# Cross-attention and sequence mixer on eight cores: earlier mask rows, small loads issued by ScalarE, and V and gates of position 0 placed between the attention pieces

## The chip, the cores and the metric

One Trainium2 chip; the kernel runs on all 8 of its cores (two dies, cores 0 to 3 and 4 to 7). Each core takes 64 of the 512 sequence rows of each of four positions; there is no exchange between cores. The metric is device microseconds of the slowest core. Engines are called TensorE (PE in the rows), VectorE (DVE), ScalarE (ACT), GpSimd (POOL) and SyncE (SP).

## The reference

```python
x = x + xattn(layernorm(x), ctx)      # per position l of 4: fp8dq(ln(x)) @ fp8dq(ctx[l]) (+ bias)
x = x + ffn(layernorm(x))             # along the 4 positions, for each of the 512 rows
def _fp8_quant_dequant(x):
    amax = jnp.max(jnp.abs(x)); scale = 448.0 / jnp.maximum(amax, EPS)
    return jnp.clip(x * scale, -448, 448).astype(float8_e4m3fn).astype(float32) / scale
# ffn, D = 512, H = 16 heads, HDK = 16, HDV = 32:
x = silu(x_prev * conv_w[:, 0] + x * conv_w[:, 1])        # x_prev: position before
q, k, v, g = silu(x @ Wq), x @ Wk, x @ Wv, x @ Wg         # q, k turned by position (rotary)
logits = einsum('bhld,hdr->bhlr', v, router_w)            # 2 routes; softmax, argmax, one-hot
norm = 1 / cumsum(onehot)                                 # how often the route was taken up to l
qk = (q * score * norm) . (k * onehot) * HDK**-0.5, causal over the 4 positions
o = layernorm over each head of (qk @ v)
out = (silu(g) * o) @ Wout
```

The scale of the quantization is one maximum over all of the normalized x and one over all of ctx, so every core reads all of x (4 MB) and all of ctx (4 MB).

## The kernel before

Every engine has one hand-written list of work; the order in that list is the order in which the engine works, and semaphores (`wait_ge`) tie the lists together. The own rows of a core are two tiles of 128 rows (tile 0: positions 0 and 1; tile 1: positions 2 and 3), in `X[:, 0]` and `X[:, 1]`.

**Front.** SyncE issues the loads in the order `LOADS`: five pieces of x (x0 and x1 hold 2 tiles, x2 to x4 hold 4), then `small` (identity, mask, routes), then six pieces of ctx, then the weights. For eight chunks of x (two tiles each) ScalarE squares x less its mean (L235) and VectorE takes the maxima (`x_max`, L378). The means come from VectorE's `moments` (L391 to L397) for chunks 0, 1, 4 and from GpSimd's `TREES` (L671, L672, ended by VectorE's `end_tree`, L403) for chunks 3, 5, 6, 7. VectorE reduces ctx in eight halves (`ctx_max`, L384) in between. TensorE spreads the mask's rows over partitions (L739), ScalarE copies them after all squares (L243) into `xm`, and GpSimd adds x (L684) after its trees. The variances of all rows are made at L422. Then follow the maximum of x (L428, TensorE's L745, VectorE's L431 to L433), GpSimd's scale (L687 to L691), the own tiles' rounding, and the maximum of ctx (L451, TensorE's L770, L453 to L456). `keep_warm(n)` (L751) is a run of n 128x128 matmuls whose result isn't used; 48 stand between the two maxima and 24 behind the second.

**Middle.** The product is made in three parts, z, a and c, of the context quantized in three forms: `ctx_z_round` on ScalarE (L257), `ctx_a_round` and `ctx_c_round` on VectorE (L459, L464). `attend((0, 1), ...)` and `attend((2, 3), ...)` (L785) run them for the two tiles. `centre_wv` (L801) makes the V weights centred over each head, which ScalarE copies as eight pieces (`take_wv`, L262). Then for each tile: `add_x1` (L480 to L485), GpSimd's power (L720), `normalise` (L489), four transposes (`turn_x1`, L810), ScalarE's `silu_first` (L270) for position 0, taps (`tap_here`, L278) and VectorE's `convolve` (L502) for the others, `silu_y` (L283).

**End.** `project_qk`, `project_v`, `project_g` (all L819) make 16 matmuls each for each position. ScalarE takes the results (`take_qk` L289, `take_v` L294 to L299, `take_g` L303). VectorE turns q and k (`turn`, L513 to L517), multiplies (`dot`, L525 and L531), and GpSimd compares the routes (`choices`, L703 to L717: `same`, `cnt`). VectorE makes the share and weight of each position (`share_of`, L536, L538), scales the dots by `same` (`pick`, L545), by the weight (first line of `weigh`, L554), and sums the values (L559 to L571). Squares (L307), sums (`head_squares`, L575), GpSimd's power (`head_powers`, L727, L728; the last position's on ScalarE, L311), `gate` (L582), `norm` (L592), `turn_z` (L858), and the output product: `project_rows` for positions 0 and 1 (L869), `project_halves` for 2 and 3 (L883), with a last addition of x1 (L599, L604).

The order on TensorE is quoted here from before, since the change lies in it:

```python
project_qk(0); attend((2, 3), "z"); attend((2, 3), "a"); attend((2, 3), "c")
project_v(0); project_qk(1); turn_x1(1); project_v(1); project_qk(2); project_v(2); project_v(3)
project_qk(3); project_g(0); project_g(1); project_g(2); project_g(3, (0, 1, 2)); turn_z(0); turn_z(1)
```

## Time and profile before

| | |
|---|---|
| median of 3 runs | 89.16 us (88.92 to 89.61) |
| profiled execution | 89.88 us, its span 88.1 us on core 2, the slowest |
| busy share of the span (core 2) | TensorE 63%, VectorE 76%, ScalarE 52%, GpSimd 30% |
| chain of waits | TensorE 45%, VectorE 24%, DMA 20%, SyncE's queue 4%, ScalarE 2%, GpSimd 1% |
| DMA | 13.84 MB, mean 157 GB/s |

By core (us; the clock is TensorE's mean granted clock as a share of 2.4 GHz):

| core | span | clock | start of L451 | start of the last L604 | between | TensorE idle before L770 |
|---|---|---|---|---|---|---|
| 0 | 87.5 | 1.000 | 36.80 | 84.92 | 48.12 | 1.62 |
| 1 | 87.7 | 0.981 | 36.97 | 85.10 | 48.13 | 2.19 |
| 2 | 88.1 | 0.961 | 36.38 | 85.50 | 49.12 | 2.79 |
| 3 | 87.4 | 1.000 | 36.71 | 84.84 | 48.13 | 1.62 |
| 4 | 87.4 | 0.998 | 36.73 | 84.85 | 48.12 | 2.95 |
| 5 | 87.5 | 0.998 | 36.79 | 84.91 | 48.12 | 2.91 |
| 6 | 87.7 | 0.981 | 36.82 | 84.93 | 48.11 | 2.22 |
| 7 | 87.9 | 0.981 | 36.81 | 85.23 | 48.42 | 2.52 |

A busy share is an average over three stages with different limits, so the table by core and the timeline are of more use than the shares: L451 ends the front, and what lies between it and the last addition is the rest of the kernel.

### The profile page before, as it was taken

What the parts mean: (1) busy time and instruction counts of PE and PEld (TensorE: products, weight loads), DVE (VectorE), ACT (ScalarE), POOL (GpSimd) and SP (SyncE); (2) the same over time, 40 slices, a digit from 0 to 9 for tenths busy, and PEclk for the clock granted to TensorE, in tenths of its full rate; (3) what the DMA queues carried; (4) which work ended last, traced back from release to release, by engine and by line L of the source; (5) the groups of instructions that cost most, each with busy time, mean ns of one, the idle gap of its engine ahead of it and who ended that gap; (6) DMA issues with size and microseconds to landing.
All of it is one profiled execution on the core that took longest, in us unless ns stands there. A gap on an engine that the chain in (4) does not pass through costs nothing.

```text
span 88.1 us, 1303 instructions; the slowest of 8 cores (87.4 to 88.1 us)
## 1 busy us (share of the span) xinstructions
PE 55.3 (63%) x439; PEld 35.9 (41%) x439; DVE 67.0 (76%) x139; ACT 45.7 (52%) x110; POOL 26.2 (30%) x40
## 2 busy tenths in 40 slices
PE   0000000392000793399999695999999999999980
PEld 0000000120000792399849461565666666442640
DVE  1073953998999999589957899963999999987330
ACT  6023569696990039069999856026626213493100
POOL 0000054859329076900001100020230796390000
PEclk9999999999999999655899999999999999999999
DMA  2999999799999999799950000022000000000221
GB/s 37 322 145 318 301 283 322 229 248 355 422 346 293 247 361 235 209 377 376 309 175 4 0 0 0 7 57 62 0 0 0 7 0 0 0 0 0 109 70 60
DMA packets 3639, 13.84 MB, mean 157 GB/s; under 512 B 817, under 2 KB 1457, under 8 KB 2481
## 3 DMA queue, kind: packets, MB, share of 16 engines
q1 hardware_dynamic: 3634, 13.77, 50.8%
q8 instruction: 3, 0.05, 0.2%
q14 instruction: 2, 0.02, 0.1%
HBM read 12.98 MB, written 0.52 MB: 153 GB/s over the span
## 4 chain that ended last, share of the span: by engine, by line
PE 45%; DVE 24%; DMA 20%; SPq 4%; ACT 2%; issue 1%; POOL 1%; ACTq 0%
PE bank L819 22%; DMA craw<-in_ctx 20%; DVE cmax L384 10%; PE bank L869 4%; PE bank L785 4%; PE bank L883 4%; DVE xmax L378 4%; PE bank L801 3%; PE bank L751 3%; SPq L169 2%; PE bank L858 2%; DVE ctx_c L464 1%; DVE ctx_a L459 1%; PE bank L810 1%; ACT y L270 1%
## 5 line engine op out<-in xcount | busy, mean ns | idle before, releaser
L235 ACT ACTIVATE squares<-X,nmean 128x512 f32<-128x512 f32 x16 | 11.1, 714 | 7.1 <-DVE nmean L396 6.9
L739 PE MATMUL bank<-mask_row,ones 1*64 1x512 f32 x8 | 3.7, 1066 | 16.7 <-DMA mask_row<-in_mask 16.7
L378 DVE TENSOR_REDUCE xmax<-squares 128x2 f32<-128x1024 f32 x8 | 9.5, 1208 | 0.3 <-ACT squares L235 0.3
L384 DVE TENSOR_REDUCE cmax<-craw 128x1 f32<-128x1024 f32 x8 | 9.4, 1213 | 0.4 <-DMA craw<-in_ctx 0.4
L257 ACT ACTIVATE ctx_z<-craw,sc 128x2048 fp8e4<-128x2048 f32 x4 | 7.9, 2001 | 3.1 <-DVEq L456 3.1
L671 POOL TENSOR_TENSOR tree<-X 128x512 f32<-128x512 f32 x4 | 5.1, 1268 | 14.0 <-DMA X<-in_x 14.0
L391 DVE BATCH_NORM_STATS2 bst<-X 128x6 f32<-128x512 f32 x6 | 3.9, 685 | 5.6 <-DMA X<-in_x 5.6
L739 PEld LDWEIGHTS bank<-mask_row,ones 1*64 1x64 f32 x8 | 0.8, 213 | 17.9 <-issue 17.9
L819 PE MATMUL bank<-Wv,y 128*64 128x264 f32 x64 | 7.7, 388 | 0.0
L819 PE MATMUL bank<-Wqk,y 128*64 128x256 f32 x64 | 7.6, 380 | 0.1
L819 PE MATMUL bank<-Wg,y 128*64 128x256 f32 x64 | 7.3, 381 | 0.0
L720 POOL TENSOR_TENSOR ln<-ln,mhalf 128x1 f32<-128x1 f32 x2 | 1.1, 548 | 20.4 <-DVE ln L485 20.4
L751 PE MATMUL bank<-ident 128*128 128x128 bf16 x72 | 6.9, 284 | 0.0
L751 PEld LDWEIGHTS bank<-ident 128*128 128x128 bf16 x72 | 6.7, 135 | 0.1
L745 PE MATMUL bank<-ident,rmax 128*128 128x128 f32 x2 | 0.8, 486 | 8.7 <-DVE rmax L428 8.7
L728 POOL TENSOR_TENSOR hrstd<-hvar,mhalf 128x16 f32<-128x16 f32 (+1 forms) x2 | 5.7, 2828 | 0.2
L819 PEld LDWEIGHTS bank<-Wqk,y 128*64 128x64 f32 x64 | 4.7, 137 | 2.3 <-issue 0.4
L819 PEld LDWEIGHTS bank<-Wv,y 128*64 128x64 f32 x64 | 4.5, 137 | 2.6 <-issue 0.2
L819 PEld LDWEIGHTS bank<-Wg,y 128*64 128x64 f32 x64 | 4.5, 137 | 2.3 <-issue 0.2
L801 PE MATMUL bank<-centre,Wvt 128*128 128x132 f32 x32 | 5.2, 331 | 0.0
L459 DVE TENSOR_SCALAR ctx_a<-craw,sc 128x2048 fp8e4<-128x2048 f32 x4 | 5.1, 1282 | 0.1
L801 PEld LDWEIGHTS bank<-centre,Wvt 128*128 128x128 f32 x32 | 5.0, 243 | 0.0
(125 smaller groups left out, 118.5 us busy)
## 6 DMA issues: line engine op xcount, KB each, us to landing
X<-in_x SPq DMA_DIRECT2D x3, 1024.0 KB, 13.0
craw<-in_ctx SPq DMA_DIRECT2D x4, 512.0 KB, 20.5
craw<-in_ctx SPq DMA_DIRECT2D x2, 1024.0 KB, 20.6
X<-in_x SPq DMA_DIRECT2D x2, 512.0 KB, 5.1
Wvt<-in_w_v_turned SPq DMA_DIRECT2D x1, 1024.0 KB, 22.0
Wqk<-in_w_qk SPq DMA_DIRECT2D x1, 1024.0 KB, 23.5
Wg<-in_w_g SPq DMA_DIRECT2D x1, 1024.0 KB, 22.6
Wo<-in_w_o SPq DMA_DIRECT2D x1, 1024.0 KB, 23.0
```

Source lines behind the costliest of these rows:

```text
L235: ins = nc.scalar.activation(squares[:, n % 3, i % PARTS, :], X[:, i, :], ACT.Square, bias=nmean[:, i:i + 1], accum_out=None if c in MOMEN ...
L257: nc.scalar.activation(ctx_z[:, l, :], craw[:, l, :], ACT.Identity, scale=sc[:, 0:1], saturate=True).then_inc(s_ctx_z, 1)
L378: nc.vector.tensor_reduce(xmax[:, c * PARTS:(c + 1) * PARTS], squares[:, n % 3, :, :], AX, ALU.max).then_inc(s_xmax, 1)
L384: return nc.vector.tensor_reduce(cmax[:, h:h + 1], craw[:, h // 2, h % 2 * width:(h % 2 + 1) * width], AX, ALU.max, apply_absolute_value=True)
L391: ins = nc.vector.bn_stats(bst[:, i, :], X[:, c * PARTS + i, :])
L459: nc.vector.tensor_scalar(ctx_a[:, l, :], craw[:, l, :], sc[:, 0:1], 0.5, ALU.mult, ALU.mult, saturate=False).then_inc(s_ctx_a, 1)
L671: link(nc.gpsimd.tensor_tensor(here[:, :, :], X[:, at, 0:D // 2], X[:, at, D // 2:], ALU.add))
L728: nc.gpsimd.tensor_tensor(hrstd[:, those, :], hvar[:, those, :], mhalf[:, 0:n * HEADS].rearrange("p (l h) -> p l h", l=n), ALU.pow).then_i ...
L739: ins = nc.tensor.matmul(ps_mask[l // 2][rows(l % 2), :], ones[:, 0:TOK], mask_row[:, l, :], start=True, stop=True)
L751: nc.tensor.matmul(ps_spare[:, 0:P], ident16[:, :], ident16[:, :], start=True, stop=True)
L801: ins = nc.tensor.matmul(ps_wv[u % 4][:, j * BLOCK:(j + 1) * BLOCK], Wv_turned[:, 2 * h + j, k * P:(k + 1) * P], centre[:, 2 * h + j, :], ...
L819: ins = nc.tensor.matmul(ps[rows(h), 0:width], y[:, l // 2, k, rows(l % 2)], w[:, k, h * width:(h + 1) * width], start=k == 0, stop=k == K ...
```

## The change

- **Loads.** `small` goes out of SyncE's list. ScalarE issues mask, identity and routes, in this order, as its first three instructions.
- **Mask rows.** ScalarE copies them after the squares of chunk 0 instead of after all squares and the identity's copy; GpSimd adds x to them ahead of its trees.
- **Warm-up.** `keep_warm(48)` becomes `keep_warm(74)`.
- **VectorE's middle.** `ctx_a_round(2)` is split; its first half goes between `add_x1(0)` and `normalise(0)`.
- **ScalarE's middle.** `take_wv(4)` goes ahead of the Silu table load, `take_wv(5)` to `(7)` behind `tap_here(0)` and ahead of `silu_y(1)`, `take_g(0)` behind `take_qk(1)`.
- **TensorE.** `project_v(0)` goes ahead of the second `attend`, and waits for the Wv pieces one by one; its result is in bank 2. `project_g(0)` goes ahead of `turn_x1(1)`. `project_rows` is one piece ahead of `turn_z(2)`.
- **End.** GpSimd multiplies `same` by the weight into a new tile `claim` (one instruction for two positions), and `pick` reads that; the multiply in `weigh` (L554) is gone, four times. VectorE's order changes with it: `turn(1)` ahead of `convolve(1)`; `share_of(0)`, `turn(2)`, then the picks; `share_of(1)` ahead of `dot(3, 1)`. On GpSimd both powers (L720) now stand ahead of `choices(0)`, and a `claims` behind each `choices`.

```diff
@@ -37,7 +37,7 @@
     SQUARE_ORDER = (0, 1, 2, 3, 4, 5, 6, 7)
-    LOADS = ("x0", "x1", "x2", "x3", "x4", "small", "c0", "c1", "c2", "c3", "c4", "c5")
+    LOADS = ("x0", "x1", "x2", "x3", "x4", "c0", "c1", "c2", "c3", "c4", "c5")
     X_LOADS = ((0,), (1,), (2, 3), (4, 5), (6, 7))
@@ -120,7 +120,7 @@
         ps_qk = bank[0], bank[6], bank[2], bank[6]
-        ps_v = bank[3], bank[7], bank[3], bank[7]
+        ps_v = bank[2], bank[7], bank[3], bank[7]
         ps_g = bank[0], bank[1], bank[4], bank[5]
@@ -175,11 +176,7 @@
             for what in LOADS:
-                if what == "small":
-                    sp.dma_start(ident[:, :], c_ident).then_inc(s_ident, 16)
-                    sp.dma_start(mask_row[:, :, :], mask).then_inc(s_maskin, 16)
-                    sp.dma_start(routes[:, :, :], w_routes).then_inc(s_routes, 16)
-                elif what[0] == "x":
+                if what[0] == "x":
                     load_x(int(what[1:]))
@@ -210,6 +207,9 @@
+            act.dma_start(mask_row[:, :, :], mask).then_inc(s_maskin, 16)
+            act.dma_start(ident[:, :], c_ident).then_inc(s_ident, 16)
+            act.dma_start(routes[:, :, :], w_routes).then_inc(s_routes, 16)
             act.wait_ge(s_const, 1)
@@ -235,12 +235,13 @@
                 ins.then_inc(s_sq, 1)
+                if n == 0:
+                    act.wait_ge(s_maskB, 1)
+                    for t in range(OWN):
+                        nc.scalar.activation(xm[:, t, :], ps_mask[t][:, :], ACT.Copy).then_inc(s_mask, 1)
...
             nc.scalar.activation(ident16[:, :], ident[:, :], ACT.Copy).then_inc(s_id16, 1)
-            act.wait_ge(s_maskB, 1)
-            for t in range(OWN):
-                nc.scalar.activation(xm[:, t, :], ps_mask[t][:, :], ACT.Copy).then_inc(s_mask, 1)
@@ -323,15 +324,18 @@
             take_own(1)
+            take_wv(4)
             nc.scalar.activation(silu_warm[:, :], mhalf[:, 0:1], ACT.Silu)
...
             tap_here(0)
+            take_wv(5)
+            take_wv(6)
+            take_wv(7)
             silu_y(1)
-            for u in range(4, 8):
-                take_wv(u)
             take_qk(0)
...
             take_qk(1)
+            take_g(0)
             tap_here(1)
@@ -455,9 +458,13 @@
-            def ctx_a_round(l):
-                nc.vector.tensor_scalar(ctx_a[:, l, :], craw[:, l, :], sc[:, 0:1], 0.5, ALU.mult, ALU.mult,
-                                        saturate=False).then_inc(s_ctx_a, 1)
+            def ctx_a_round(l, half_=None):
+
+                at = slice(0, K * D) if half_ is None else slice(half_ * K * D // 2, (half_ + 1) * K * D // 2)
+                ins = nc.vector.tensor_scalar(ctx_a[:, l, at], craw[:, l, at], sc[:, 0:1], 0.5, ALU.mult, ALU.mult,
+                                              saturate=False)
+                if half_ != 0:
+                    ins.then_inc(s_ctx_a, 1)
@@ -541,18 +548,15 @@
                 n = l + 1
-                dve.wait_ge(s_same, l // 2 + 1)
+                dve.wait_ge(s_claim, l // 2 + 1)
                 nc.vector.scalar_tensor_tensor(out=coef[:, l, 0:n, :],
                                                in0=dots[:, DOT_AT[l] * HEADS:(DOT_AT[l] + n) * HEADS].rearrange("p (m h) -> p m h", m=n),
-                                               scalar=0.5 * HDK ** -0.5, in1=same[:, l, 0:n, :], op0=ALU.mult,
+                                               scalar=0.5 * HDK ** -0.5, in1=claim[:, l, 0:n, :], op0=ALU.mult,
                                                op1=ALU.mult).then_inc(s_pick, 1)
...
                 n = l + 1
-                dve.wait_ge(s_weight, l // 2 + 1)
                 dve.wait_ge(s_pick, l + 1)
-                link(nc.vector.tensor_tensor(coef[:, l, 0:n, :], coef[:, l, 0:n, :],
-                                             weight[:, l, :].unsqueeze(1).broadcast_to([P, n, HEADS]), ALU.mult))
                 values = spent[:, 2048:2048 + n * 2 * BLOCK].rearrange("p (g c) -> p g c", c=BLOCK)[:, :, 0:P]
@@ -613,8 +617,9 @@
             add_x1(0)
+            ctx_a_round(2, 0)
             normalise(0)
-            ctx_a_round(2)
+            ctx_a_round(2, 1)
             ctx_c_round(2)
@@ -623,21 +628,21 @@
             normalise(1)
+            turn(1)
             convolve(1)
-            turn(1)
             dot(0, 2)
+            share_of(0)
+            turn(2)
             pick(0)
             pick(1)
-            share_of(0)
             weigh(0)
             weigh(1)
-            turn(2)
             dot(2, 1)
             head_squares(0, 2)
+            share_of(1)
             dot(3, 1)
...
             pick(3)
-            share_of(1)
             weigh(2)
@@ -662,6 +667,10 @@
+            pool.wait_ge(s_x[0], 16)
+            for t in range(OWN):
+                pool.wait_ge(s_mask, t + 1)
+                nc.gpsimd.tensor_tensor(xm[:, t, :], xm[:, t, :], X[:, t, :], ALU.add).then_inc(s_xm, 1)
             for n, c in enumerate(TREES):
@@ -679,9 +688,6 @@
-            for t in range(OWN):
-                pool.wait_ge(s_mask, t + 1)
-                nc.gpsimd.tensor_tensor(xm[:, t, :], xm[:, t, :], X[:, t, :], ALU.add).then_inc(s_xm, 1)
             pool.wait_ge(s_const, 1)
@@ -715,12 +721,21 @@
                     nc.gpsimd.tensor_tensor(cnt[:, two, :], same[:, two, 0, :], same[:, two, 1, :], ALU.add).then_inc(s_cnt, 1)
+            def claims(t):
+
+                pool.wait_ge(s_weight, t + 1)
+                n = 2 * t + 2
+                two = slice(2 * t, 2 * t + 2)
+                nc.gpsimd.tensor_tensor(claim[:, two, 0:n, :], same[:, two, 0:n, :],
+                                        weight[:, two, :].unsqueeze(2).broadcast_to([P, 2, n, HEADS]), ALU.mult).then_inc(s_claim, 1)
+
             for t in range(OWN):
...
                 nc.gpsimd.tensor_tensor(ln2[:, t, 1:2], ln2[:, t, 0:1], mhalf[:, 0:1], ALU.pow).then_inc(s_rstd2, 1)
-                if t:
-                    choices(0)
+            choices(0)
+            claims(0)
             choices(1)
+            claims(1)
             def head_powers(first, n):
@@ -765,7 +780,7 @@
             pe.wait_ge(s_mask, 2)
-            keep_warm(48)
+            keep_warm(74)
             pe.wait_ge(s_cmax, 1)
@@ -811,9 +826,11 @@
-            def project(ps, w, l, width, blocks=range(K)):
+            def project(ps, w, l, width, blocks=range(K), pieces=None):
                 for k in blocks:
+                    if pieces:
+                        pe.wait_ge(s_wve, pieces[k])
                     pe.wait_ge(s_y[l], (k + 1, 1, k // 2 + 1, 1)[l])
@@ -824,15 +841,19 @@
                     pe.wait_ge(s_wve, 8)
+                if l == 2:
+                    pe.wait_ge(s_ve, 1)
                 if l == 3:
...
             def project_v(l):
-                pe.wait_ge(s_wve, 8)
-                if l >= 2:
-                    pe.wait_ge(s_ve, l - 1)
-                project(ps_v[l], Wv[:, :, :, :].rearrange("p k h n -> p k (h n)"), l, 2 * BLOCK).then_inc(s_V, 1)
+                if l == 2:
+                    pe.wait_ge(s_wve, 6)
+                if l == 3:
+                    pe.wait_ge(s_ve, 2)
+                project(ps_v[l], Wv[:, :, :, :].rearrange("p k h n -> p k (h n)"), l, 2 * BLOCK,
+                        pieces=(5, 5, 6, 8) if l == 0 else None).then_inc(s_V, 1)
@@ -858,18 +879,17 @@
-            def project_rows(blocks):
+            def project_rows():
...
                 pe.wait_ge(s_qe, 4)
-                for b in blocks:
+                for b in range(K):
                     h, j = b // 2, b % 2
...
                                                Wo[:, b, :], start=b == 0, stop=b == K - 1)
-                if blocks[-1] == K - 1:
-                    ins.then_inc(s_E, 1)
+                ins.then_inc(s_E, 1)
@@ -894,27 +914,24 @@
             project_qk(0)
-            attend((2, 3), "z")
-            attend((2, 3), "a")
-            attend((2, 3), "c")
             project_v(0)
+            attend((2, 3), "zac")
             project_qk(1)
+            project_g(0)
             turn_x1(1)
...
             project_qk(3)
-            project_g(0)
             project_g(1)
...
             project_g(3, (3,))
-            project_rows((0, 1, 2))
+            project_rows()
             turn_z(2)
-            project_rows((3,))
             turn_z(3)
```

## Rows read from the trace of the kernel before

**Rows 1.** Timeline of core 2: start us, us, engine line op out<-in [idle before <-releaser].

```profile
21.77 1.22 DVE L384 TENSOR_REDUCE cmax<-craw 128x1 f32<-128x1024 f32 x1 [0.37 <-DMA craw<-in_ctx]
...
25.95 2.48 POOL L684 TENSOR_TENSOR xm<-xm,X 128x512 f32<-128x512 f32 x2 [3.25 <-ACT xm L243]
26.61 0.63 DVE L422 TENSOR_SCALAR vpe<-ssq 128x16 f32<-128x16 f32 x1
...
36.38 0.16 DVE L451 TENSOR_REDUCE cmax<-cmax 128x1 f32<-128x8 f32 x1
...
85.50 0.42 DVE L604 TENSOR_TENSOR X<-bank,x1h 128x256 f32<-128x256 f32 x1 [1.30 <-PE bank L883]
```

**Rows 2.** Timeline of core 1, VectorE.

```profile
23.50 0.42 DVE L403 TENSOR_REDUCE tsum<-tree 128x2 f32<-128x256 f32 x1 [0.38 <-POOL tree L672]
...
36.97 0.16 DVE L451 TENSOR_REDUCE cmax<-cmax 128x1 f32<-128x8 f32 x1
...
85.10 0.42 DVE L604 TENSOR_TENSOR X<-bank,x1h 128x256 f32<-128x256 f32 x1 [1.30 <-PE bank L883]
```

**Rows 3.** The page: slices of 2.2 us (clock, GB/s), and a group of section 5.

```profile
PEclk9999999999999999655899999999999999999999
...
GB/s 37 322 145 318 301 283 322 229 248 355 422 346 293 247 361 235 209 377 376 309 175 4 0 0 0 7 57 62 0 0 0 7 0 0 0 0 0 109 70 60
...
L459 DVE TENSOR_SCALAR ctx_a<-craw,sc 128x2048 fp8e4<-128x2048 f32 x4 | 5.1, 1282 | 0.1
```

**Rows 4.** Timeline of core 0, warm-up and middle.

```profile
30.08 5.33 PE L751 MATMUL bank<-ident 128*128 128x128 bf16 x48
...
48.72 0.66 PE L810 MATMUL bank<-ident,xn 128*128 128x128 f32 x4 [0.68 <-DVE xn L489]
...
49.39 0.20 ACT L326 ACTIVATE silu_warm<-mhalf 128x1 f32<-128x1 f32 x1
...
51.69 1.06 PE L785 MATMUL bank<-ctx_z,xqT 128*64 128x512 fp8e4 x8
...
52.25 1.21 ACT L262 ACTIVATE Wv<-bank 128x264 f32<-128x264 f32 x4
...
53.55 1.05 PE L785 MATMUL bank<-ctx_a,xqT 128*64 128x512 fp8e4 x8 [0.80 <-DVE ctx_a L459]
...
54.81 1.05 PE L785 MATMUL bank<-ctx_c,xqT 128*64 128x512 fp8e4 x8 [0.21 <-DVE ctx_c L464]
...
55.70 1.95 PE L819 MATMUL bank<-Wv,y 128*64 128x264 f32 x16
...
57.48 1.89 PE L819 MATMUL bank<-Wqk,y 128*64 128x256 f32 x16
...
59.30 0.65 PE L810 MATMUL bank<-ident,xn 128*128 128x128 f32 x4
```

**Rows 5.** Timeline of core 0, end.

```profile
64.07 0.30 DVE L545 SCALAR_TENSOR_TENSOR coef<-dots,same 128x8 f32<-128x8 f32 x2
64.29 0.25 DVE L536 RECIPROCAL share<-cnt 128x16 f32<-128x16 f32 x1
...
64.79 0.17 DVE L554 TENSOR_TENSOR coef<-coef,weight 128x8 f32<-128x8 f32 x1
...
67.85 0.60 DVE L525 TENSOR_TENSOR craw<-craw 128x384 f32<-128x384 f32 x1
...
69.49 0.22 POOL L715 TENSOR_TENSOR cnt<-pairs 128x16 f32<-128x16 f32 x1
...
76.57 2.79 PE L869 MATMUL bank<-Wo,X 128*64 128x512 f32 x12
...
78.92 0.42 DVE L592 TENSOR_TENSOR X<-X,hrstd 128x256 f32<-128x256 f32 x1 [0.42 <-POOL hrstd L728]
...
80.83 0.44 PE L858 MATMUL bank<-ident,X 128*128 128x128 f32 x2
```

**Rows 6.** Instructions of L396: count, duration ns min/median/max, first and last start.

```profile
L396 DVE TENSOR_SCALAR nmean<-mv x3: 169/170/539, 5.8 to 16.8; 128x2 f32<-128x2 f32 x3
```

6 lines of the change are left out of this document (3 added, 3 removed).

## Prediction

> **What bounds the kernel now.** I read the views in this order. The table of cores comes first: the slowest core, core 2, has a mean clock of 0.961 and a span of 88.1 us, the four at 0.998 or more have 87.4 or 87.5. The chain of waits comes second: 45% TensorE, 24% VectorE, 20% DMA, and only 1% GpSimd. So no single engine is the bound; I cut the span in three and ask in each what ends last.
>
> Front, up to the reduction of the eight context maxima (L451). VectorE is without a pause from about 15 us; its only waits are for the first context load on core 2 (0.37 us, until 21.77) and for GpSimd's last tree on core 1 (0.38 us) [rows 1, 2]. The reduction starts at 36.38 on core 2, at 36.97 on core 1 (the latest of the eight) [rows 1, 2] and at 36.80 on core 0 (table of cores).
>
> From there to the last addition (L604) core 1 takes 85.10 - 36.97 = 48.13 us and core 2 takes 85.50 - 36.38 = 49.12 us [rows 1, 2]. The difference of 1.0 us is TensorE's granted clock, which on core 2 shows tenths of 6, 5, 5 and 8 in the slices from 35 to 44 us, thus 1.2 GHz for most of them, and 2.4 GHz behind them [rows 3]; in front of that TensorE had stood idle for 2.8 us (table of cores). Core 2 therefore ends last though it was first at L451.
>
> Middle and end, read on core 0 (no such loss). ScalarE is free for y of position 0 at 49.50, at 49.39 + 0.20 less a small overlap, when its table warmer ends [rows 4]: it is the limit there, TensorE and VectorE are not. Then TensorE waits 0.80 and 0.21 us for VectorE's context pieces a and c [rows 4]. From the share of positions 0 and 1 at 64.29 [rows 5] on, VectorE works nearly without a gap to the z of position 3.
>
> **Front.** The mask's path (eight matmuls, two copies, two additions) moves from 25 to 28 us to the stretch before the trees.
> - Gain at L422. That tensor_scalar takes 0.63 us and ends when the first of GpSimd's two mask additions does (started 25.95, two in 2.48) [rows 1]; a tensor_scalar of this kind takes 0.17 as a rule and 0.54 at the longest, beside one of GpSimd's trees [rows 6]. With no addition there: 0.63 - 0.17 = **-0.46 us**, on VectorE, on every core. The bounds are 0 and -0.5.
> - The additions are paid for around 8 to 11 us. An nmean of position 1 may be held by 0.5 to 1 us there; VectorE's and ScalarE's waits for x loads of 3 us and less cover it. If the cover were gone it would cost that 1 us.
> - The three small loads (64, 8 and 4 KB) leave SyncE's queue, where they stood between x and context, so the context loads are issued earlier; they are now issued by ScalarE beside x0, and its first table load comes later by the issue of three, ahead of its first squares still. The context's first piece may come sooner. On core 2 that ends 0.37 us of waiting, but on core 1, which is the last, nothing waits for it; the tree of x's last chunk does [rows 2]. Counted: 0 (bounds 0 and -0.4). The x loads behind the small ones come later: 76 KB at the 248 GB/s of that slice is 0.3 us [rows 3]; the ramp before x0 lands may hide it. I take half, **+0.15 us** (low bound 0). The high bound is the dip itself: where the small loads pass, two slices of 2.2 us run at 229 and 248 GB/s instead of 355 behind them, which is (126 + 107) x 2.2 / 355 = 1.4 us of transfer [rows 3].
> - The Trainium skill (DMA: Bandwidth & Descriptors, "Issuing engines are not separate DMA queues") says that transfers issued by different engines interleave on the same 16 DMA engines, so that another issuer saves only issue time. By that rule the dip isn't removed but moved ahead of x, and the sum would be up to 1.25 us higher.
>
> **Clock.** Warm-up matmuls grow from 48 to 74. On core 0 48 took 5.33 us, 0.11 each [rows 4], and TensorE then waited 1.6 us (core 0) to 2.9 us (cores 4 and 5) for the context maximum (table of cores). The 26 more take 2.9 us at that rate and about half at twice the clock, so the idle time falls to about 1 us or none. Then no core should fall to 1.2 GHz, and every core has the 48.13 us of core 1. The last core becomes core 1, with 85.10 for 85.50: **-0.40 us** (bounds 0, and -1.0 where core 2 would also have been the last at L451).
>
> **Middle**, core 0's times. ScalarE takes one Wv piece ahead of the table load: four take 1.21, so 0.30 us [rows 4], and y of position 0 starts at 49.80 for 49.50. Q and K of 0 end and V of 0 starts at 51.69 + 0.30 = 51.99. A block of 16 of these matmuls starts 57.48 - 55.70 = 1.78 us before the next; a context piece is 1.05 long less the same overlap of 0.17, so 0.88 [rows 4]. V ends at 53.77, z follows, a at 54.65 (VectorE has a ready at 53.55), c at 55.53 for 54.81. The filled waits were 1.0 us wide and V is 1.78, and ScalarE adds 0.3: x1 of the second tile is **0.7 us later**. V's later pieces are taken at about 52.4, before its third block wants the last at 53.3. Then QK of 1 (56.41) and gates of 0 (58.19) end at 59.97; the transposes were at 59.30 and would be at 60.0 by the later x1 [rows 4]: the gates fit, with no cover left.
>
> The half ctx_a ahead of `normalise(0)` is 0.64 us of VectorE (half of the 1.28 us of a whole one [rows 3]), put where VectorE waits for GpSimd's power: counted 0. The transposes of the first tile start at 48.72 on core 0, 0.8 us before y [rows 4]; if the half holds GpSimd's power for its 0.64 us, ScalarE's new 49.80 still hides it, barely. The Trainium skill (SBUF — State Buffer, "Who interferes with whom") speaks for such a hold: a tensor_scalar in a two-port mode locks out GpSimd until it ends. By it the cover is used up but the sum stays.
>
> **End.** All that hangs on the second tile is 0.7 later, the count included. `turn(1)` and `dot(0,2)` go ahead, but `share_of(0)` waits for GpSimd, so VectorE stands for about 1.4 us. From its start to `dot(2,1)` before: 67.85 - 64.29 = 3.56; after, less two multiplies (0.17 each, taken as 0.20 with the gap behind), plus two picks (64.07 to 64.29, 0.22): +0.70 - 0.40 + 0.22 = +0.52 [rows 5]. The sums of squares then end at 70.2, and `share_of(1)` waits for the second count, 69.71 + 0.70 = 70.4 (0.25 more); the third multiply saves 0.22: +0.55. The fourth saves nothing, since the norm of position 2 waits for GpSimd's power anyway (0.42 us) [rows 5], and `claims(1)` ahead of the first power leaves it 0.3 us in time. The output rows now run in one piece: 12 matmuls take 2.79, so 16 take 3.7, from 77.1 to 80.8, and the turn of z 2 ends at 81.25, 0.1 before z of 3 arrives (80.83 + 0.55 = 81.38) [rows 5]: hidden, 0.4 if the cover goes. Middle and end: **+0.55 us** (bounds -0.3, if a and c aren't pushed back, and +1.0).
>
> **Sum.** 36.97 - 0.46 + 0.15 + 48.13 + 0.55 = 85.34 against 85.50: -0.16 us. The profiled execution took 89.88 us (88.1 of span and 1.8 around it), so 89.7; the median of the runs shown is 0.72 below the profiled one, and I carry the difference to it: 89.16 - 0.16 = **89.0 us**.
>
> **Rivals.** A measurement tells 1% (0.9 us) from no change.
> - Better front and clock. The waits for the first context piece count (-0.4), x isn't delayed (-0.15), and cores at 1.2 GHz are usual in unprofiled runs too, so that the clock gives its whole 1.0 instead of 0.4 (-0.6): 87.9 to 88.4, taken as 88.2. For: half of the cores had a lower mean clock. Against: from L451 to the last L604 three of those four lost 0.3 us or nothing by it (table of cores). Chance 0.25.
> - **Slower: the small loads in front of x.** The dip of 1.4 us lands on the x loads instead of 0.15: 89.0 + 1.25 = 90.2. It decides from about 1.1 us on. For: the two slow slices stand just where these loads pass. Against: the slice at 4.4 to 6.6 us, without them, is slow as well (145), so small packets need not be the cause [rows 3]. Chance 0.17.
> - The warm-up doesn't do what it says. At 0.11 us for all 74, the run is 8.2 us long and starts at 29.6: it would end at 37.8, 1.3 after the maximum is there; with a late rise of the clock it costs 0.2 to 0.5, or a core still falls to 1.2 GHz and the gain of 0.4 is gone: 89.4, at worst 90.2. Chance 0.13.
> - The forecast, within 0.5 us of 89.0: chance 0.45.
>
> Range: 88.1 (the first rival but its edge) to 90.1 (most of the slower cases). Faster by over 1%: 0.20 of the first rival and 0.03 of the forecast, 0.23. Slower: 0.13 + 0.04 + 0.02 = 0.19. Within 1%: 0.58.
>
> **What would show it.** L422 at 0.17 us; x's last chunk on GpSimd at its old time within 0.3; all clocks at 1.0 and 74 matmuls that end before L451; c of the second tile 0.7 us later relative to L451; VectorE idle over 1 us ahead of `share_of(0)`; L451 to the last L604 48.7 us on every core. If that last number is below 48.1, the middle was mis-sized; if x4's tree starts over 1 us late, the small loads were.

## The result and the profile after

The changed kernel takes 92.11 us (median of 4 runs, 91.48 to 92.33) against 89.31 beside it (4 runs, 88.92 to 89.61): a ratio of 1.0305, 95% interval 1.0234 to 1.0375. It is slower by 2.8 us, and the forecast (89.0, range 88.1 to 90.1) missed it. The profiled execution took 91.9 us with a span of 89.7 us. Here and below a time is the median of all executions, while a ratio leaves out those in which one die was over 1% slower than the other at a lower clock, or that took over 1.5% more than the fastest of the same kernel.

The table of cores of the changed kernel (us from the first to the last instruction, mean granted clock):

```profile
core 0: 87.8 us, clock 1.000
core 1: 89.1 us, clock 0.981
core 2: 87.3 us, clock 1.000
core 3: 89.4 us, clock 0.981
core 4: 88.1 us, clock 1.000
core 5: 89.7 us, clock 0.981
core 6: 88.1 us, clock 1.000
core 7: 88.9 us, clock 0.981
```

Four cores have a lower mean clock again, but not for the reason of before. The page of the changed kernel (core 5, the slowest; slices of 2.2 us; then the chain of waits):

```profile
PEclk9999999999999999999999999999999999759999
...
PE 28%; DVE 25%; DMA 18%; POOL 13%; ACT 9%; issue 3%; SPq 2%; DVEq 0%; ACTq 0%; POOLq 0%
```

The 1.2 GHz of the slices around 38 us [rows 3] is gone, and a new one stands at 76 to 81 us, in the end. And GpSimd, which had 1% of the chain, now has 13%, so its waits are the first place to look.

Timeline of the changed kernel, core 5 (start us, us, engine line op, out<-in, then idle before and its releaser):

```profile
26.90 0.17 DVE L425 TENSOR_SCALAR vpe<-ssq 128x16 f32<-128x16 f32 x1
...
29.46 6.07 PE L766 MATMUL bank<-ident 128*128 128x128 bf16 x74
...
36.19 0.16 DVE L454 TENSOR_REDUCE cmax<-cmax 128x1 f32<-128x8 f32 x1
...
46.76 0.74 DVE L464 TENSOR_SCALAR ctx_a<-craw,sc 128x1024 fp8e4<-128x1024 f32 x1
46.92 0.99 POOL L734 TENSOR_TENSOR ln<-ln,mhalf 128x1 f32<-128x1 f32 x1 [9.56 <-DVE ln L492]
...
64.21 0.25 DVE L543 RECIPROCAL share<-cnt 128x16 f32<-128x16 f32 x1 [1.42 <-POOL cnt L723]
...
67.68 0.63 ACT L308 ACTIVATE X<-X 128x512 f32<-128x512 f32 x1 [1.67 <-DVE X L575]
68.22 0.16 ACT L295 ACTIVATE route<-bank 128x8 f32<-128x8 f32 x1
68.28 0.38 ACT L298 ACTIVATE craw<-bank 128x264 f32<-128x264 f32 x1
...
68.75 0.27 POOL L709 TENSOR_SCALAR wins<-craw 128x16 f32<-128x16 f32 x1 [3.62 <-ACT craw L298]
...
70.28 0.22 POOL L721 TENSOR_TENSOR cnt<-pairs 128x16 f32<-128x16 f32 x1
70.53 0.25 DVE L543 RECIPROCAL share<-cnt 128x16 f32<-128x16 f32 x1 [1.17 <-POOL cnt L721]
...
71.07 0.70 POOL L729 TENSOR_TENSOR claim<-same,weight 128x64 f32<-128x64 f32 x1 [0.57 <-DVE weight L545]
71.86 0.20 POOL L742 TENSOR_SCALAR hvar<-hvar 128x16 f32<-128x16 f32 x1
72.14 2.94 POOL L743 TENSOR_TENSOR hrstd<-hvar,mhalf 128x16 f32<-128x16 f32 x1
...
74.36 0.68 DVE L586 TENSOR_TENSOR X<-X,craw 128x512 f32<-128x512 f32 x1
75.21 0.69 DVE L596 TENSOR_TENSOR X<-X,hrstd 128x512 f32<-128x512 f32 x1 [0.17 <-POOL hrstd L743]
...
75.96 0.66 PE L879 MATMUL bank<-ident,X 128*128 128x128 f32 x4 [2.30 <-DVE X L596]
...
77.19 5.35 PE L890 MATMUL bank<-Wo,X 128*64 128x512 f32 x16
...
87.11 0.42 DVE L608 TENSOR_TENSOR X<-bank,x1h 128x256 f32<-128x256 f32 x1 [1.30 <-PE bank L903]
```

The same place in the kernel before, core 1:

```profile
68.90 6.64 PE L819 MATMUL bank<-Wg,y 128*64 128x256 f32 x60
...
70.68 2.93 POOL L728 TENSOR_TENSOR hrstd<-hvar,mhalf 128x16 f32<-128x16 f32 x1
...
74.00 0.68 DVE L582 TENSOR_TENSOR X<-X,craw 128x512 f32<-128x512 f32 x1
74.78 0.69 DVE L592 TENSOR_TENSOR X<-X,hrstd 128x512 f32<-128x512 f32 x1
...
75.53 0.66 PE L858 MATMUL bank<-ident,X 128*128 128x128 f32 x4
```

**Front.** The tensor_scalar of the variances takes 0.17 us (0.63 in [rows 1]), the 74 warm-up matmuls end at 35.53 on this core, and the maximum of ctx starts at 35.46 to 36.32 on the eight cores, before at 36.38 to 36.97. **Middle.** x1 of the second tile comes 19.83 us after that maximum, before 19.16 (core 0): the forecast 0.7. **End.** `share_of(0)` waits 1.42 us, as forecast. But `share_of(1)` waits 1.17 us where 0.25 was forecast, GpSimd's power of positions 0 and 1 (L743) starts 72.14 - 36.19 = 35.95 us after the maximum, before 70.68 - 36.97 = 33.71 (core 1), and TensorE stands for 2.30 us ahead of the first `turn_z`, where before its gates lasted up to that moment. The norm (L596) waits for two things that come at nearly the same time: VectorE's own `gate` (L586) ends at 75.04, GpSimd's power at 75.08. Before, the power had ended at 73.61 and the gate at 74.68, so VectorE's list alone set the norm. Behind the gap the clock falls. On core 0, which kept 2.4 GHz, the same 16 matmuls of `project_rows` take:

```profile
77.03 3.65 PE L890 MATMUL bank<-Wo,X 128*64 128x512 f32 x16
```

From the maximum to the last addition, cores 0, 2, 4 and 6 take 49.21 to 49.25 us, cores 1, 3, 5 and 7 50.57 to 50.92; before it was 48.12, the forecast 48.7.

### The profile page after: what moved, and what is told of

Its sections match the earlier page's. It is cut to its first block, busy times and chain, and to the rows that moved or that the text cites. A ratio compares the mean times of both kernels' runs of the same rounds, so it can differ in the third digit from the quotient of the medians.

```text
span 89.7 us, 1354 instructions; the slowest of 8 cores (87.3 to 89.7 us)
## 1 busy us (share of the span) xinstructions
PE 55.5 (62%) x465; PEld 36.8 (41%) x465; DVE 67.0 (75%) x136; ACT 45.3 (51%) x110; POOL 26.8 (30%) x42
## 4 chain that ended last, share of the span: by engine, by line
PE 28%; DVE 25%; DMA 18%; POOL 13%; ACT 9%; issue 3%; SPq 2%; DVEq 0%; ACTq 0%; POOLq 0%
DMA X<-in_x 18%; DVE cmax L387 9%; PE bank L836 9%; PE bank L800 6%; PE bank L890 6%; ACT ctx_z L258 4%; PE bank L903 4%; DVE xmax L381 4%; POOL hrstd L743 3%; POOL tree L680 3%; SPq L170 2%; POOL tree L681 2%; DVE conv L509 1%; PE bank L879 1%; POOL ln L734 1%
## 5 line engine op out<-in xcount | busy, mean ns | idle before, releaser
L760 PEld LDWEIGHTS bank<-ident,rmax 128*128 128x128 f32 x2 | 0.5, 309 | 23.4 <-issue 23.4
L766 PE MATMUL bank<-ident 128*128 128x128 bf16 x98 | 7.6, 252 | 0.0
L766 PEld LDWEIGHTS bank<-ident 128*128 128x128 bf16 x98 | 7.4, 117 | 0.1
L743 POOL TENSOR_TENSOR hrstd<-hvar,mhalf 128x16 f32<-128x16 f32 (+1 forms) x2 | 5.4, 2716 | 0.2
L464 DVE TENSOR_SCALAR ctx_a<-craw,sc 128x2048 fp8e4<-128x2048 f32 (+1 forms) x5 | 5.3, 1067 | 0.1
L890 PE MATMUL bank<-Wo,X 128*64 128x512 f32 x16 | 5.4, 830 | 0.0
L471 DVE TENSOR_SCALAR ctx_c<-ctx_a 128x2048 fp8e4<-128x2048 fp8e4 x4 | 4.9, 1227 | 0.1
```

The source lines that it names most:

```text
L464: ins = nc.vector.tensor_scalar(ctx_a[:, l, at], craw[:, l, at], sc[:, 0:1], 0.5, ALU.mult, ALU.mult, saturate=False)
L471: nc.vector.tensor_scalar(ctx_c[:, l, :], ctx_a[:, l, :], HW_MAX / 2, -HW_MAX / 2, ALU.min, ALU.max, saturate=False).then_inc(s_ctx_c, 1)
L743: nc.gpsimd.tensor_tensor(hrstd[:, those, :], hvar[:, those, :], mhalf[:, 0:n * HEADS].rearrange("p (l h) -> p l h", l=n), ALU.pow).then_i ...
L766: nc.tensor.matmul(ps_spare[:, 0:P], ident16[:, :], ident16[:, :], start=True, stop=True)
L890: ins = nc.tensor.matmul(ps_out[0][rows(l), :], zT[:, l, j * P + h * TOK:j * P + (h + 1) * TOK], Wo[:, b, :], start=b == 0, stop=b == K - 1)
```

## The experiments

Four questions had to be told apart: what the gap in TensorE's work costs through the clock; what makes the other 1.1 us; what the front gives by itself; and why the changed kernel has 2.2 us around its span, before 1.8. "End" below is the time from the start of the maximum of ctx to that of the last addition. All kernels are the changed one with an edit, unless "before" is named.

**On a first chip.** Gates of position 0 back behind Q and K of 3:

```diff
             project_qk(1)
-            project_g(0)
             turn_x1(1)
...
             project_qk(3)
+            project_g(0)
             project_g(1)
```

> The changed kernel with the gates of position 0 back where they were before (TensorE: ahead of the gates of 1; ScalarE's take likewise). Theory A, the clock: the 1.8 us of matmuls moved away from the end left TensorE idle for 2.3 us ahead of the first z, and half of the cores fell to 1.2 GHz behind that; with the gates back the idle time is about 0.5 us, no core falls, from the context maximum to the last addition every core takes about 49.2 us (the undisturbed cores of the changed kernel: 49.2; the disturbed ones: 50.6 to 50.9), the slowest span is about 88.0 and the time about 90.3 us. Rival B, the order: the output rows in one piece and VectorE's new order cost the time on all cores, the clock only colours it; then the span stays at 89.5 or above and the time at 91.5 to 92.

95.39 us (`take_g(0)` moves back on ScalarE with it); neither theory had such a time. 30 warm-up matmuls in the gap:

```diff
+            pe.wait_ge(s_ge, 1)
+            for _ in range(30):
+                nc.tensor.matmul(ps_zT[0][:, 2 * P:3 * P], ident16[:, :], ident16[:, :], start=True, stop=True)
             turn_z(0)
```

> The changed kernel with 30 matmuls of no use (128x128) on TensorE behind the gates of position 3's first three blocks, into a free part of the bank. They only fill idle time (1.2 to 1.8 us of 2.3). Theory A, the clock: no core falls to 1.2 GHz, all take 49.2 us from the context maximum on, time about 90.3 us. Rival B, the order: nothing changes, 92 us. Rival C: the cores fall because of what lies before the gap (less dense matmuls), then some still fall, time 91 to 92.

96.39 us, ratio 1.0754 (1.0672 to 1.0835). V of position 3 taken ahead of the squares:

```diff
-            square_o(0, 2)
             take_v(3)
+            square_o(0, 2)
```

> The changed kernel with one swap on ScalarE: it takes V of position 3 ahead of squaring o of positions 0 and 1. Theory D, the queue: in the changed kernel the squares wait for VectorE's later sums, V of 3 stands behind them, GpSimd's second round of choices starts 1.5 us later relative to the context maximum than before, and VectorE waits 1.2 us for its count. With the swap that wait falls to 0.3 us or less; cores that don't fall in clock take 48.4 from the context maximum to the end instead of 49.2. The gap ahead of z shrinks too, to about 1.3 us, so fewer or no cores fall: 89.8 to 91.2 us. Rival: GpSimd's choices are late because of V itself; then the wait stays at 1.2 us and the time at 92.

94.27 us. These three times say nothing of the theories. The page of the first kernel (gates back) shows why:

```profile
PEclk9999999999999999999999988888888888888887
```

From about 54.5 us on all eight cores have a granted clock of 0.8125 (the 8s), neither 1.0 nor 0.5, to the end of this execution. No execution of the fillers' kernel on another chip showed it (below), so it is not that edit's. The Trainium skill (TensorE: Matmul & The Clock Gate, Part 1) names this third state, 13/16 of the clock, as a limit on the current that takes a whole die. The trace agrees in the ratio, but not in the die: in the third kernel cores 0 and 1 had it from about 55 us on while cores 2 and 3 of the same die kept 1.0 throughout. These two can be read (core 2):

```profile
67.51 0.18 ACT L295 ACTIVATE route<-bank 128x8 f32<-128x8 f32 x1 [1.23 <-PE bank L836]
...
67.95 0.63 ACT L308 ACTIVATE X<-X 128x512 f32<-128x512 f32 x1
...
69.96 0.25 DVE L543 RECIPROCAL share<-cnt 128x16 f32<-128x16 f32 x1 [0.34 <-POOL cnt L721]
```

The wait of `share_of(1)` falls from 1.17 to 0.34 us, TensorE's gap from 2.30 to 1.46, and the end to 48.37 and 48.38, as forecast (48.4). Both `claims` are still in this kernel. In the changed kernel `take_v(3)` is ready long before but stands in ScalarE's list behind the squares of o(1), which come late because `weigh` now follows `share_of(0)` and `turn(2)`; that holds GpSimd's second choices, the second count and `share_of(1)`.

And of the first kernel, gates back, ten core executions kept the full clock (0.999 or more), and none of them has the 0.981 that a late fall leaves in the mean.

The front alone, which is before with the change's small loads on ScalarE, its early mask rows on ScalarE and GpSimd, and

```diff
-            keep_warm(48)
+            keep_warm(74)
```

> The kernel before with the front of the change alone: small loads issued first by ScalarE, mask rows early, 74 warm-up matmuls. By the traces the context maximum comes 0.65 to 0.8 us earlier and no core falls to 1.2 GHz at the first maxima: from the maximum to the end 48.1 us on every core, slowest span 87.1, time about 88.5 us if what lies around the span stays at 1.8 us. Rival E: the changed kernel has 2.2 us around its span where before has 1.8; if a DMA queue of ScalarE's own costs that, this kernel shows it too and comes to 88.9 to 89.3 us.

89.59 us (10 runs), ratio 0.9974 (0.9939 to 1.0008). All clocks are 1.0, the end is 48.11 to 48.12, the maximum starts at 35.94 to 37.15. The clock's repair and the shorter L422 are real, but x's last chunk starts on GpSimd at 18.8 to 20.0 (before 18.5 to 19.4), and the latest core has no gain at the maximum. By the time, the front is worth 0.0 to 0.5 us; both times of the expectation (88.5; 88.9 to 89.3) missed.

**On a second chip.** The changed kernel again; V of 0 back behind the pieces; 48 warm-up matmuls; V and gates of 0 both back:

```diff
-            project_v(0)
             attend((2, 3), "zac")
+            project_v(0)
```

```diff
-            keep_warm(74)
+            keep_warm(48)
```

> The changed kernel, unchanged, as a control. In its first runs no core showed 0.81 of the clock; three of its variants, run on one chip, showed 0.81 from 54.5 us on or from 80.8 us on, on two to eight cores, and took 94 to 96 us, while the kernel before stayed at 89.7 beside them. Theory F, the kernel: the fall to 0.81 at 54.5 us comes from this kernel's denser TensorE work up to there and shows here only where the chip is near its limit; then this run has it too on the same chip: 94 to 96 us. Theory G, the variants: what they add (gates or fillers at the end, an earlier V take) brings it; then this run repeats 92.1 us with clocks of 1.0 and 0.981.

> The changed kernel with V of position 0 back behind the second tile's attention pieces; its gates stay early. Theory F: TensorE again waits for pieces a and c up to 54.5 us, so the fall to 0.81 there is gone or later, on all cores. In time: x1 of the second tile as before (19.2 us behind the context maximum for 19.8), but its transposes now stand behind V, QK of 1 and gates of 0, about 1.0 us later than in the changed kernel, so 50.3 us from the maximum to the end at full clock; TensorE's gap ahead of z stays near 2.3 us, half the cores fall to 1.2 GHz: 92.5 to 93.5 us. If V's place is not what brings the 0.81, this run shows 0.81 from 54.5 us and 95 us or more.

> The changed kernel with 48 warm-up matmuls for 74. Theory F with the warm-up as the cause: fewer matmuls at 29 to 36 us, no fall to 0.81 at 54.5 us. The first fall to 1.2 GHz at 36 to 42 us comes back on about half the cores (0 to 1 us each). If the warm-up has no part in it, the time and clocks are those of the control plus 0 to 0.5 us.

> The changed kernel with V and gates of position 0 both where they were; front, weighted sameness, rows in one piece and VectorE's order stay. Theory A: TensorE is busy up to the first z, no fall to 1.2 GHz at 75 to 81 us. x1 of the second tile comes 19.2 us behind the context maximum, 0.6 us sooner than in the changed kernel, and so does all behind it: 48.7 us from the maximum to the end on every core with full clock (before: 48.12), about 89.7 us. Under theory F no core shows 0.81. If the 0.81 shows here too, neither V nor gates bring it.

| kernel | us | ratio (interval) | end, cores at full clock | end, fallen cores | TensorE's gap |
|---|---|---|---|---|---|
| changed again | 91.98 | 1.0294 (1.0209 to 1.0378) | 49.2 | 50.66 to 50.87 | 2.3 |
| V back | 93.13 | 1.0402 (1.0336 to 1.0468) | 50.5 | 51.8 to 52.1 | 2.3 |
| 48 warm-ups | 92.04 | 1.0281 (1.0197 to 1.0364) | 49.2 | 50.6 to 51.0 | 2.3 |
| V and gates back | 90.69 | 1.0131 (1.0067 to 1.0195) | 49.45 | none | 0.6 |

V in front is worth its place once the gates have moved: without it, V ends late, the gates behind it hold the second tile's transposes (24.4 us after the maximum for 23.1, core 0). With both back no core falls and 1.3 us return; yet the end is still 1.3 us above before (forecast 0.6 above), although TensorE's order is that of before but for the rows in one piece. So TensorE's order isn't the cause of that part. Forty-eight warm-ups bring back the fall at 35 to 42 us, on three of the eight cores; two of these had no late fall and still took 49.2 us, the third had both and took 50.96. In time the kernel is as the one with 74, so the repaired clock of the front has no gain here that the measurement tells.

**On a third chip.**

> The changed kernel with 30 idle matmuls in TensorE's gap ahead of the first z, a second time, hoping for a chip on which no core shows 0.81. Theory A, the clock after the gap: no core at 1.2 GHz at 75 to 81 us, 49.2 us from the context maximum to the end on all eight, slowest span about 88.3, time about 90.6 us (1.5 less than the control's 92.0). Rival B, the order of the output rows: 92 us still. If 0.81 appears again from 54.5 us on beside a kernel before that has none, the added matmuls bring it (theory G), not the chip.

90.56 us, ratio 1.0115 (1.0052 to 1.0178); the end is 49.20 to 49.24 on the eight cores, every clock of the profiled execution is 0.999 or more. TensorE on core 0:

```profile
73.84 1.85 PE L932 MATMUL bank<-ident 128*128 128x128 bf16 x30
76.22 0.66 PE L879 MATMUL bank<-ident,X 128*128 128x128 f32 x4 [0.53 <-DVE X L596]
...
77.45 2.79 PE L890 MATMUL bank<-Wo,X 128*64 128x512 f32 x12
```

Matmuls of no use in the gap take 1.4 us off the kernel and move nothing else: the price of the gap was the clock behind it. The forecast (90.6) holds, and the rival, the order of the output rows, is out for this part. Next, the kernel with V and gates back and `take_v(3)` ahead of the squares:

> The changed kernel with V and gates of position 0 back, and V of 3 taken by ScalarE ahead of the squares of o. Theory D, the queue on ScalarE: of the 1.33 us by which the kernel without the swap (49.45) is longer than before (48.12) between the context maximum and the end, the swap gives 0.85 back, as it did on two undisturbed cores: 48.6 us, time 89.9 us. Rival: with V and gates back TensorE is the limit at the first z, and the swap gives nothing there: 49.3 to 49.45, 90.7 us.

90.27 us, ratio 1.0078 (1.0043 to 1.0113); the end is 48.78, 0.67 less than without the swap (forecast 0.85), and TensorE has no gap. Then, on the kernel before, the weighted sameness alone (both `claims`, `share_of` ahead of the picks, VectorE's order otherwise as before):

```diff
-            pick(0)
-            pick(1)
             share_of(0)
+            pick(0)
+            pick(1)
...
+            claims(0)
             choices(1)
+            claims(1)
```

> The kernel before with the weighted sameness alone: GpSimd multiplies sameness by weight, the four multiplies of VectorE go, and each pair of picks stands behind its share and waits for GpSimd (otherwise VectorE's old order). By the rows of the changed kernel GpSimd's product ends 0.6 to 0.7 us behind the weight; the picks wait 0.45 to 0.7 us twice and save 0.2 four times: from the context maximum to the end 48.1 to 48.6, and since the output ends with position 3, about +0.3: 90.0 us. Rival: the product costs nothing (48.12 less 0.4): 89.3 us. It also tells whether the 0.35 us more around the span (2.15 for 1.8) come with this part.

92.17 us, ratio 1.029 (1.0227 to 1.0353), where 90.0 was expected: a miss. The end is 49.66 to 49.69 at full clock and 51.3 to 51.4 on the two cores (0 and 4) that fell late. TensorE's gap ahead of the first `turn_z` is 1.63 to 1.69 us, with all gates in their old place. Timeline, core 1:

```profile
71.07 0.32 POOL L721 TENSOR_TENSOR claim<-same,weight 128x64 f32<-128x64 f32 x1 [1.94 <-DVE weight L539]
...
71.47 0.20 POOL L734 TENSOR_SCALAR hvar<-hvar 128x16 f32<-128x16 f32 x1
...
71.76 3.63 POOL L735 TENSOR_TENSOR hrstd<-hvar,mhalf 128x16 f32<-128x16 f32 x1
...
75.52 0.69 DVE L590 TENSOR_TENSOR X<-X,hrstd 128x512 f32<-128x512 f32 x1 [1.40 <-POOL hrstd L735]
```

The sums of squares were ready at 69.17 and the second count at 69.13. GpSimd is idle for 1.94 us, because `claims(1)` waits for the second weight and the power stands behind it: it starts 35.75 us after the maximum, before 33.71, and takes 3.63 us for 2.93. Here the norm waits 1.40 us for it. The two late cores also show that the fall costs as much (1.6 to 1.7 us) with the output rows in two pieces as it does with one.

Last, before with the front, but its small loads issued by SyncE (the edit against the front's kernel, its main line):

```diff
-    LOADS = ("x0", "x1", "x2", "x3", "x4", "c0", "c1", "c2", "c3", "c4", "c5")
+    LOADS = ("small", "x0", "x1", "x2", "x3", "x4", "c0", "c1", "c2", "c3", "c4", "c5")
```

> The front alone as in the earlier run (0.9974 of before), but the three small loads are issued by SyncE ahead of x instead of by ScalarE beside it. Theory H: what the front lost was x landing late because the small loads share the DMA engines with it; in a queue of their own or ahead in the same queue makes no difference but 1.3 us of issue, by which all x loads start later: the maximum 0.3 to 1.3 us later than with ScalarE's issue, 89.9 to 90.9 us. Rival: two queues at once are what costs; then this one is faster than 89.6, down to 89.2 us.

90.20 us, ratio 1.0081 (1.0045 to 1.0116); the maximum starts at 36.55 to 37.96, the end is 48.12. By the two ratios, taken on two chips, the loads cost 1.0 us more from SyncE than from ScalarE, by the starts of the maximum 0.6 to 0.8. Theory H holds: SyncE issues the first x load at 1.99 us for 0.73, 1.26 us later, and the difference lies within that.

**On a fourth chip.** The new theory J: the second claims are at fault. Four kernels: before with `claims(0)` alone; the changed kernel with `claims(1)` gone and positions 2 and 3 weighted by VectorE; before with the front, `claims(0)`, `turn(2)` behind `share_of(0)` and `take_v(3)` first; the changed kernel with VectorE's and GpSimd's end of before. The order lines of the second:

```diff
             claims(0)
             choices(1)
-            claims(1)
...
-            share_of(1)
             dot(3, 1)
             pick(2)
             pick(3)
+            share_of(1)
```

> The kernel before, with GpSimd's weighted sameness for positions 0 and 1 alone; positions 2 and 3 are weighted by VectorE as before. Theory J: in the claims-only kernel the cost was the second claims, which stand in GpSimd's list ahead of the power of the first two positions (start 71.76 us for 70.68, end 75.39 for 73.61) and must wait for the second weight. Without them that power starts when the sums of squares are there: the maximum of ctx to the last addition takes 48.1 to 48.3 us (one wait of 0.36 for the claims against two multiplies of 0.17 saved), TensorE has no gap ahead of the first turn_z beyond the 0.4 of before, no core at 1.2 GHz, and the time is that of before within 0.3. Rival K: the wait of VectorE for GpSimd between share and pick, and the later sums behind it, are what costs: then 49.6 us as in the claims-only kernel and the time about 1.5 us above before.

> The changed kernel, with the second claims gone: positions 2 and 3 are weighted by VectorE as before, and dot(3, 1) and the picks are again ahead of share_of(1). Theory J: both chains that met at the norm of positions 0 and 1 become shorter, GpSimd's power starts right behind the second count (about 34.4 us after the maximum, 35.7 in the changed kernel), VectorE doesn't stand ahead of share_of(1) (1.17 us before), the norm comes 0.8 us earlier, TensorE's gap is 1.5 instead of 2.3 us, and a core at the full clock takes 48.3 to 48.5 us from the maximum to the last addition, not 49.2. Whether half of the cores still fall to 1.2 GHz at 1.5 us of gap is open: with it 91.0 to 91.6 us, without 90.2. Rival K: ScalarE's take_v(3) behind the squares sets the second count and everything hangs on that: 48.9 to 49.2 us.

> An attempt at a better kernel: before, with the change's front (small loads issued by ScalarE, early mask rows, 74 warm-up matmuls), the weighted sameness for positions 0 and 1 alone with turn(2) between share_of(0) and the picks so that nothing waits for it, and take_v(3) ahead of the squares on ScalarE. Theory J: VectorE saves two multiplies (0.34 us) and waits for nothing new, and its work sets the end: 47.8 us from the maximum to the last addition, the time 0.5 to 0.6 us below before (0.34 and the 0.2 that the front alone gave). Rival: TensorE's gates, which end at 75.5 where the first turn_z starts, become the limit: 48.1 us, and 0.2 below before.

> The changed kernel with the whole end of VectorE and GpSimd put back: no claims, the orders of before (rows still in one piece). It shows what the middle and TensorE's new order cost by themselves. From the maximum to the last addition a core at the full clock takes 48.12 + 0.7 = 48.8 us, of which the 0.7 is V of position 0 ahead of the pieces; so 0.4 of the 1.1 us belongs to the end. TensorE's gap ahead of the first turn_z is about 1.7 us (gates of 0 are gone from there); if the gap alone makes the clock fall, cores 49.5 to 50.3 and the time 91.0 to 91.5; if it takes the 2.3 us of the changed kernel, none falls and the time is 90.3. The time around the span: 1.8 if the end's edits carry the extra 0.35 us, 2.1 to 2.3 if the middle's do.

| kernel | us | ratio (interval) | end (full clock) | gap | around the span |
|---|---|---|---|---|---|
| before, first claims | 89.71 | 1.0029 (0.9999 to 1.0058) | 48.36 | 0.25 | 1.80 |
| changed, first claims only | 90.33 | 1.0078 (1.0044 to 1.0113) | 48.59 | 1.54 | 2.09 |
| front, first claims, take_v(3) first | 89.30 | 0.9979 (0.9953 to 1.0005) | 47.94 | 0 | 2.08 |
| changed, end of before | 90.14 | 1.0045 (1.0002 to 1.0088) | 48.74 | 1.69 | 1.81 |

The forecasts of the ends were 48.1 to 48.3, 48.3 to 48.5, 47.8 and 48.8; that of the third kernel's time, 0.5 to 0.6 us below before, missed. Theory J holds for the kernel before: there the second claims are worth 49.67 - 48.36 = 1.3 us of end, 0.7 of it by the longer power. In the changed kernel the end falls by 49.23 - 48.59 = 0.64 and the gap from 2.30 to 1.54 us, but this edit does two things: it takes `claims(1)` out, and it puts `share_of(1)` back behind `dot(3, 1)` and the picks, where its wait for the count is filled. Neither was run without the other. The norm had waited only 0.17 us for the power there, and with V of 3 taken first, both claims in place, the end was 48.37. So in the changed kernel most of the delay hung on the late second count, and what the claims alone cost isn't shown. The changed kernel with first claims only, core 0:

```profile
71.81 0.31 DVE L555 SCALAR_TENSOR_TENSOR coef<-dots,same 128x24 f32<-128x24 f32 x2
71.88 0.20 POOL L748 TENSOR_SCALAR hvar<-hvar 128x16 f32<-128x16 f32 x1
72.04 0.24 DVE L543 RECIPROCAL share<-cnt 128x16 f32<-128x16 f32 x1
72.17 2.93 POOL L749 TENSOR_TENSOR hrstd<-hvar,mhalf 128x16 f32<-128x16 f32 x1
...
75.39 0.69 DVE L603 TENSOR_TENSOR X<-X,hrstd 128x512 f32<-128x512 f32 x1
```

The power starts 72.17 - 37.12 = 35.05 us after the maximum (35.95 before this edit), and VectorE waits neither for the count nor for the power. The last row of the table gives the middle by itself: 48.74 - 48.12 = 0.62, forecast 0.7. Five of its ten executions, those of 90.5 to 92.05 us, had one to three cores with the late fall; three of them are not in its ratio, which is too low by that.

**Around the span.** On a third chip again, the better-kernel attempt without claims, and with `turn(2)` back:

```diff
             share_of(0)
-            turn(2)
             pick(0)
...
             weigh(1)
+            turn(2)
```

> The better-kernel attempt without the claims: GpSimd and the weights as before, but share_of(0) and turn(2) still ahead of the picks, and take_v(3) ahead of the squares. The attempt took 47.94 us from the maximum to the last addition but had 2.1 us around its span (before 1.8), which ate the gain. If the moved turn(2) brings the 0.3 us around the span, it is at 2.1 here; if the claims on GpSimd do, it is at 1.8 to 1.9. From the maximum to the last addition: 48.1 plus the 0.2 to 0.4 for which VectorE waits for the count without the picks to fill it: 48.3 to 48.5.

> The better-kernel attempt with turn(2) behind weigh(1) again, as before. VectorE waits 0.37 us for the claims: 48.36 us from the maximum to the last addition as in the kernel with the first claims alone. Around the span: 1.8 to 1.9 if the moved turn(2) brings the extra 0.3 us, 2.1 if it is the claims together with the front or take_v(3).

89.54 us (ratio 0.9984, 0.9949 to 1.0019), end 48.30, around the span 1.86 in the mean of 10 runs; and 89.50 us (0.9997, 0.996 to 1.0035), end 48.34, 2.07. The moved `turn(2)` is not the cause. By the means of each run, the extra stands in all thirteen runs that have claims and the front's loads together (2.07 to 2.27), and in none with the front and no claims (1.82 to 1.87) or the first claims without the front (1.80); both claims without the front have 1.97. By what mechanism the claims (an instruction, a tile and a semaphore more) lengthen the time outside the span wasn't found.

No version was measurably faster than the kernel before. The best, with the first claims and `take_v(3)` first, has 0.18 us less from the maximum to the end and an earlier maximum, and gives 0.28 us back around the span; its interval includes 1.

## Why the prediction was wrong, point by point

In the profiled executions: forecast 89.72, measured 91.9, so 2.18 us. They are 0.55 (end at full clock, 49.23 for 48.68), 1.69 (the fall, 50.92 for 49.23), 0.4 (around the span, 2.2 for 1.8) less 0.47 (maximum at 36.19, forecast 36.97 - 0.46 + 0.15 = 36.66). The other 0.93 us of the 3.11 between the medians is the last step of the sum: it carried the 0.72 by which the median of before lies below its profiled execution, but the changed kernel's median lies 0.21 above.

Two steps failed. The largest is one that the prediction put at nothing: what TensorE does in the place that the gates of position 0 left, and its clock behind it (1.4 to 1.7 us). The other is a term of the sum that was mis-sized: the wait of `share_of(1)`, 0.25 in the sum and 1.17 measured, which with the claims behind it makes the 0.55 of the end.

- **Front: right in its parts.** L422 at 0.17; beside the two mask additions at 8.48 an nmean took 1.15 us for 0.17; the last chunk of x started at 18.3 to 19.2 us on the eight cores, before at 18.5 to 19.4, so not later. The maximum came 0.47 earlier than the sum had it. Alone the front gives too little to be told from nothing. Issued by SyncE ahead of x, the small loads put the maximum 0.6 to 0.8 us later than with ScalarE's issue. The Trainium skill (DMA: Bandwidth & Descriptors, "Issuing engines are not separate DMA queues") says that another issuer saves only issue time; the trace agrees, as that is less than the 1.26 us by which the issue of x came later. What the prediction made of it, a dip moved ahead of x at up to 1.25 us, did not come in the changed kernel; the front alone had its last chunk up to 0.6 us late, and its latest core gained nothing at the maximum.
- **First fall of the clock: right, its gain not seen.** No core falls at 36 to 42 us; with 48 matmuls three do. The 74 end before the maximum on six cores, and 0.17 and 0.06 us behind its start on cores 3 and 4, at no cost (from it to L456 0.73 to 0.75 us on every core). The rival with an overrunning warm-up is out, and so is that with the loads in front of x. But the 0.40 us of the sum stand in no time: 92.04 us with 48 and 91.98 with 74.
- **Middle: right.** x1 of tile 2 0.67 later (forecast 0.7), the whole middle 0.62. The half piece of ctx_a did lengthen GpSimd's power beside it, 0.99 for 0.55 us; y of position 0 started at the end of the table warmer all the same. The Trainium skill (SBUF — State Buffer, "Who interferes with whom") has such a lock by a tensor_scalar in a two-port mode; the longer power agrees with it.
- **`share_of(1)` waits 0.25: wrong, 1.17.** The 0.7 by which all is late was added to the count, but `take_v(3)` behind the squares of o(1) wasn't followed; ScalarE's list was read in its durations, not in what each entry stands behind. The swap gives 0.85 in the changed kernel and 0.67 with V and gates back (0.34 left of the wait).
- **"`claims(1)` ahead of the first power leaves it 0.3 us in time": wrong.** It compared the power's finish with VectorE's norm in the times of before, and forgot that the claims wait for a weight, made by VectorE, which waits for the count. A multiply of 0.17 us taken from VectorE put 0.57 us of wait and 0.70 of claims in front of a power of 2.94 that the norm needs. Here the power came 0.17 us too late for a norm that was itself late by the count; in the kernel before, where nothing else was late, the claims cost 1.3 us of end and open a gap of up to 1.69 by themselves.
- **The gates' old place: not priced at all, the largest step.** The prediction asked whether gates of 0 fit in the middle ("with no cover left") and not what TensorE does where they had stood. TensorE now ends its gates 1.1 us earlier after the maximum (37.47 for 38.57) and the first `turn_z` comes 1.2 later (39.77 for 38.56; half of it the middle's, as 39.16 with the end of before shows): that is the gap of 2.3. The rows in one piece are hidden at 2.4 GHz, as the prediction had it; with 3.4 us at 1.2 GHz they take 5.35 us for 3.65, `turn_z(2)`, whose data is ready at 79.7, starts at 82.48, and the cost is 1.4 to 1.7 us. "All clocks 1.0" was asked only of the front.
- **The rivals.** None was this one. The nearest was a core that still falls to 1.2 GHz, in the wrong stretch. The forecast of `share_of(0)`, idle over 1 us, came true (1.42).

The chances (slower: 0.19) were too low for a change that moves work out of a place where TensorE was continuously busy up to the last dependent stage.

## What to carry to other kernels

When work is moved to fill a wait, price the hole that it leaves: look up what the engine does just there, and whether anything behind it is bound by that engine's clock. When an instruction is given to a nearly idle engine, its busy share is no cover: list what is queued behind it there, and put it behind the long instruction that the critical path needs, or leave it. Every wait should be followed through the in-order list of each engine that it passes; here a copy that had its data stood behind one that hadn't.
